# Running sums of a depthwise convolution in PSUM instead of SBUF, and the next block's index arithmetic between the two pairs of channel tiles

## What was changed

The four taps of a channel tile no longer accumulate in the SBUF tile `u`, but in a half of the PSUM bank `po` (the bank of the products by pixel), which has room for two tiles at a time. ScalarE's SiLU reads that half and writes `u`. Tiles 2 and 3 reuse the halves of tiles 0 and 1, so their first tap waits for the SiLUs of these two, and the SiLUs wait for both tiles of a pair. VectorE's work of `indices` and `next_block`, so far at the end of the phase, moves between the two pairs.

```diff
+        def tap_sum(m):
+            return po[:, m % 2 * 256:m % 2 * 256 + CHUNK]
...
                         for m in range(MT):
-                            act.wait_ge(s_u, START + MT * c + m + 1)
-                            act.activation(u[:, m, :], u[:, m, :], ACT.Silu, bias=held.cb[:, m:m + 1]
+                            act.wait_ge(s_u, START + MT * c + m // 2 * 2 + 2)
+                            act.wait_ge(s_ops, START + c)
+                            act.activation(u[:, m, :], tap_sum(m), ACT.Silu, bias=held.cb[:, m:m + 1]
                                            ).then_inc(s_us, 1)
...
                             dve.wait_ge(s_xb, START + MT * c + m + 1)
-                            dve.wait_ge(s_ops, START + c)
-                            dve.tensor_scalar(u[:, m, :], src, held.cw[:, m, j:j + 1], None, ALU.mult
+                            if m < 2:
+                                dve.wait_ge(s_ob, START + c)
+                            else:
+                                dve.wait_ge(s_us, START + MT * c + 2)
+                            dve.tensor_scalar(tap_sum(m), src, held.cw[:, m, j:j + 1], None, ALU.mult
                                               ).then_inc(s_tap, 1)
                         else:
...
-                            dve.scalar_tensor_tensor(out=u[:, m, :], in0=src, scalar=held.cw[:, m, j:j + 1],
-                                                     in1=u[:, m, :], op0=ALU.mult, op1=ALU.add
+                            dve.scalar_tensor_tensor(out=tap_sum(m), in0=src, scalar=held.cw[:, m, j:j + 1],
+                                                     in1=tap_sum(m), op0=ALU.mult, op1=ALU.add
                                                      ).then_inc(s_tap if j else s_u, 1)
...
                     if before:
+                        if after:
+                            dve.wait_ge(s_yp, START + a + 1)
                         taps(c, (0, 1))
+                    indices(n + 1, g)
+                    if g:
+                        next_block(n + 1)
+                    if before:
                         taps(c, (2, 3))
                         dve.wait_ge(s_u, START + MT * (c + 1))
                         dve.tensor_copy(xb[:, :, 0:HALO], xb[:, :, CHUNK:CHUNK + HALO]).then_inc(s_hal, 1)
                         gate(c)
-                    indices(n + 1, g)
-                    if g:
-                        next_block(n + 1)
```

## The computation

```python
x = x + _L0_conv_ref(_gn(x), ...)     # 1x1 conv, offsets by a 3x3 conv, bilinear samples at 9 offsets, 3x3 depthwise, 1x1
x = x + _L1_conv_ref(_gn(x), ...)

# in layer 0, for each of 4 groups
Ia, Ib, Ic, Id = gather(y0, x0), gather(y1, x0), gather(y0, x1), gather(y1, x1)
interp = wa * Ia + wb * Ib + wc * Ic + wd * Id

# layer 1
xz = einsum('blc,dc->bld', x_flat, W_in)
x_branch, z_branch = split(xz, 2)
u = depthwise_conv(x_branch, conv_w, padding=(3, 0))      # 4 taps, 512 channels
u = silu(u + conv_b)
y = 4 * u * silu(z_branch)                                # y1 + y2 + y3 + y4 are four times u
out = einsum('bld,cd->blc', y, W_out)
```

## Where the time went without the edit

| what | value |
|---|---|
| time, median of 3 runs | 13719.2 us |
| the profiled execution's own time | 13711.36 us |
| its span in the profile | 13709.7 us |
| GpSimd busy | 9893.7 us (72%) |
| VectorE busy | 9819.6 us (72%) |
| TensorE matmuls busy | 10202.0 us (74%) |
| ScalarE busy | 2474.2 us (18%) |
| 16 DMA engines moved | 1761.23 MB, mean 128 GB/s |

### One profiled run, no edit

One profiled execution on the slowest core, in us unless ns is written; L12 is line 12 of the kernel. 1 busy time (PEld: TensorE's weight loads), 2 busy tenths in 40 slices (PEclk: granted clock), 3 DMA queues, 4 the chain that ended last, 5 costly groups with the idle time before them and its releaser, 6 DMA issues. The chain is left out here.

```text
span 13709.7 us, 156799 instructions
## 1 busy us (share of the span) xinstructions
PE 10202.0 (74%) x53635; PEld 6110.5 (45%) x53635; DVE 9819.6 (72%) x8962; ACT 2474.2 (18%) x5377; POOL 9893.7 (72%) x10419
## 2 busy tenths in 40 slices
PE   5666666666777777787787787777777777777779
PEld 3333333333444444444444444444444444444447
DVE  6666666666777777777777777777777777777765
ACT  2111111111121111111111111111111111111124
POOL 5777777777777777777777777777777777777740
PEclk8888888888888888888888888888888888888889
DMA  6444444444444444444444444444433433333321
GB/s 207 137 139 138 142 139 137 139 134 124 134 132 131 133 131 133 131 132 131 127 131 133 131 133 131 134 131 133 129 118 119 122 118 122 119 121 119 122 80 44
DMA packets 1048590, 1761.23 MB, mean 128 GB/s; under 512 B 425040, under 2 KB 687536, under 8 KB 1048368
## 3 DMA queue, kind: packets, MB, share of 16 engines
q0 software_dynamic: 500352, 1369.06, 32.8%
q1 hardware_dynamic: 466480, 324.39, 8.3%
q10 hardware_dynamic: 81664, 66.54, 1.5%
HBM read 1569.15 MB, written 190.05 MB: 128 GB/s over the span
## 5 line engine op out<-in xcount | busy, mean ns | idle before, releaser
L609 POOL DMA_INDIRECT b_room<-table,b_idx x10368 | 9849.3, 950 | 3240.1 <-issue 3239.2
L1146 DVE TENSOR_REDUCE b_samp<-b_room 128x1152 f32<-128x4608 f32 x576 | 4658.3, 8087 | 658.6 <-PE b_ptr L839 607.2
L855 PE MATMUL b_pcv<-b_room,held_wf 128*64 128x380 f32 (+1 forms) x28416 | 4505.7, 478 | 0.0
L1141 DVE TENSOR_TENSOR b_room<-b_room,b_pwt 128x4608 f32<-128x4608 f32 x576 | 2852.1, 4952 | 1303.3 <-DMA b_room<-table,b_idx 1234.9
L839 PE MATMUL b_ptr<-held_ident,b_samp 128*128 128x128 f32 x5184 | 1153.6, 374 | 3320.2 <-DVE b_samp L1146 3251.8
L855 PEld LDWEIGHTS b_pcv<-b_room,held_wf 128*64 128x64 f32 x28416 | 2004.5, 137 | 2477.0 <-issue 2476.6
L839 PEld LDWEIGHTS b_ptr<-held_ident,b_samp 128*128 128x128 f32 x5184 | 785.1, 187 | 3721.2 <-issue 1982.6
L630 ACT ACTIVATE b_room<-b_ptr 128x384 f32<-128x384 f32 x1728 | 820.9, 489 | 8071.7 <-PE b_ptr L839 8021.4
L849 PE MATMUL b_pcv<-b_room,held_wf 128*128 128x380 f32 (+2 forms) x3552 | 1208.1, 496 | 35.4 <-DVE b_x L1155 17.8
L1184 DVE TENSOR_SCALAR b_side<-b_side,held_cw 128x192 f32<-128x192 f32 x576 | 191.5, 333 | 1173.9 <-ACT b_side L651 1169.3
L849 PEld LDWEIGHTS b_pcv<-b_room,held_wf 128*128 128x128 f32 x3552 | 689.1, 199 | 471.8 <-issue 64.7
(11 more groups left out here) (133 smaller groups left out, 5167.3 us busy)
## 6 DMA issues: line engine op xcount, KB each, us to landing
b_room<-table,b_idx POOLq DMA_INDIRECT x10368
b_ywin<-y_t SPq DMA_DIRECT2D x96, 576.0 KB
table<-b_yp SPq DMA_DIRECT2D x576, 96.0 KB
b_side<-x_t SPq DMA_DIRECT2D x281, 192.0 KB, 2.9
b_xres<-x_t SPq DMA_DIRECT2D x192, 192.0 KB
x_t<-b_x SPq DMA_DIRECT2D x192, 192.0 KB
b_xx<-x_t SPq DMA_DIRECT2D x144, 192.0 KB
y_t<-b_ych ACTq DMA_DIRECT2D x144, 192.0 KB, 2.4
```

What stands on the lines that cost most here:

```text
L609: pool.indirect_dma_start(out=corners[q][:, t, :], out_offset=None, in_=rows, in_offset=bass.IndirectOffsetOnAxis(ap=idx[g][:, q, t:t + 1] ...
L855: mm = pe.matmul(dst[h * CG:(h + 1) * CG, :, cols], held.wf[:, g, 4 * h + j, 3 * dy + dx, :], src, start=False, stop=a == len(order) - 1 a ...
L1141: dve.tensor_tensor(v, v, bc(wt[g][:, q, :, :, :].rearrange("p t x y -> p (t x y)").unsqueeze(2), [P, 4 * SLOTS, CG]), ALU.mult).then_inc( ...
L1146: dve.tensor_reduce(samp[:], corners[q].rearrange("p t (k c) -> p t c k", k=4), AXIS.X, ALU.add).then_inc(s_samp[g][q], 1)
```

## On the chip

The edit hardly moved the run time (-0.18%).

The kernel after takes 13698.0 us (median of 20 runs, 13694.03 to 13700.2), the kernel before 13722.26 us on the same chip (median of 20 runs). Two of those 20, at 22692.24 and 26485.7 us, stand apart and do not enter the ratio; the other 18 took 13716.92 to 13727.29 us. The ratio is 0.9982 with a 95% interval of [0.9975, 0.9988]: 24.3 us or 0.18% faster.

A forecast was written before the change was run, and what follows sets the result against it. GpSimd's stream of 10368 gathers, 0.95 us each plus 0.30 us of issue, was taken to bound images 0 to 3. From 13719 us, some 15 us saved at the taps gave 13704 us, range 13680 to 13724 us.

The forecast's parts named there:

- The tap's share of the gathers' delay: Gathers beside VectorE's taps, images 1 to 3: taps carry about 0.6 of the 40 us, or 24 us.
- an upper bound of 40 us: Gathers in phases with taps: 0.0052 us longer each than in image 0, the most taps, SiLU and gate together cost.
- some 15 us of the 24: Taps' running sum in PSUM, inputs still read in SBUF: some 15 us of the taps' 24 us taken as saved.
- The feared way to the other side: VectorE's stretched phase releases corner buffers late, GpSimd waits 0.3 us in each of 144 phases: 43 us, 13762 us; slower 0.05.

The follow-up runs named there:

- run 33: Not a label but a count: the unchanged kernel before, run 33 times beside the four follow-up kernels; median 13739.22 us.

## Review

### Why the prediction was right, and which of its terms was too small

The main cause: GpSimd's gathers set the time of images 0 to 3, and VectorE's taps held them up, above all by multiply-adds whose two tensor inputs both lay in SBUF. With the running sum in PSUM only one input is left there, the gathers beside multiply-adds keep their plain length (187 of them were 59 ns longer on average before, 206 not at all after), and the kernel takes 13698.0 instead of 13722.3 us. Moving the second input to PSUM and nothing else took the kernel from 13739.2 to 13722.1 us in a later session; keeping it in SBUF while the result went to PSUM left it at 13751.1 us.

The gathers are the bound. The prediction read this from 10368 gathers of 0.95 us and 0.30 us of issue with 0.9 us of waiting for VectorE. The runs bear it out: with the sums in PSUM but the index arithmetic at its old place, VectorE waited 157.7 us in front of the taps for ScalarE's SiLUs, which the kernel before does not show, and the whole gain was there nevertheless (13716.1 against 13739.2 us). VectorE's products (the first tap of each tile) became slower by the change (333 to 419 ns) while the kernel became faster.

The new order won nothing. The prediction said so, since neither the indices nor the gate lies on the path. With the order changed alone the kernel took 13747.5 against 13739.2 us, a ratio of 1.0005 [0.9996, 1.0014].

The tap's share of the gathers' delay. The prediction set an upper bound of 40 us, by comparing a gather's length in image 0, without taps, with that in image 1, and gave the taps 24 us of it by the gathers of one phase. Windows in all four images give 38.9 us before and 13.0 us after (the excess: what the gathers of images 1 to 3 take above the length that a gather has in image 0), so 26 us went, and the timed gain is 24.3 us. By all gathers of images 1 to 3 the taps' share was 27.5 us. The 24 us were sized nearly right, with some luck: they rest on five gathers of one phase, and what a tap adds to a single gather varies from nothing to 0.25 us.

The step that was too small is the next one: "some 15 us of the 24" were taken as saved, because the taps still read their inputs in SBUF. There was no row behind this. The runs showed that a multiply-add with one input in SBUF costs the gathers nothing that can be seen: with only the second input moved to PSUM, the 188 gathers beside multiply-adds alone were no longer than the median of image 0, and neither were those beside multiply-adds and products in the kernel after. The taps' whole share was saved, not 15 of 24: the timed gain is 24.3 us. The difference of 9 us between the two is partly hidden in the forecast, since the kernel before took 13722.3 us in the comparison and not the 13719 us from which the 15 were taken off; so 13704 us came out only 6 us too long, within the range of 13680 to 13724 us.

The Trainium skill, "SBUF — State Buffer", section "Who interferes with whom", states that a VectorE instruction with two SBUF inputs contends with a GpSimd instruction that reads SBUF, and that one with at most one SBUF input, outside the two-port modes, does not contend. The gathers take their lists of indices from SBUF (the tile `b_idx` in their rows), and the trace agrees: the excess is 40.7 us with the second input in SBUF and 15.5 us with it in PSUM. The same section lists the tensor-scalar operation among those that can take a two-port mode. The trace agrees so far as a product took 338 ns from SBUF to SBUF and 419 ns into PSUM, and a gather beside two of the former took 1.01 us; the mode itself no run shows.

The feared way to the other side, samples that release their buffers late, did not come about: GpSimd's wait for them is 1.5 us after, against 0.9 us before.

The excess that is left, 12 to 13 us, lies beside the gate, whose two inputs both lie in SBUF: in the kernel after the 147 gathers beside the gate and no tap are 10.5 us longer in all. No run moved an input of the gate, so what this would give back stays open.

### What to carry to other kernels

Where GpSimd's indirect gathers set the time, look at the gathers that run beside each kind of VectorE instruction: here those beside multiply-adds with two SBUF inputs were the longer ones, and moving one of the inputs into PSUM gave the time back even though VectorE itself got slower. A reordering on an engine for which the bound engine waited 0.9 us in all won nothing here. When an effect is a few nanoseconds an instruction, compare it with a stretch of the same execution that lacks the suspect, here image 0.

### What the hardware showed that was not expected

The same gathers of image 0 took 0.9460 to 0.9465 us on average in three of the six profiled executions and 0.9485 to 0.9490 us in the other three; 0.0025 us times 10368 is some 26 us. The kernel with the order changed alone ran 13717.7 us in its profiled execution, with 0.946 us, and 13747.5 us in the median. The kernel before, run 33 times beside it, took 13714.6 us once and 13735.0 to 13744.5 us in the other 32. What sets the level is not known, and only one execution of each kernel was profiled.

The delay of one gather by a multiply-add with both inputs in SBUF varies: in one phase, with the sums written to PSUM and the second input in SBUF, three gathers beside multiply-adds took 1.18, 0.97 and 1.01 us, where a gather without one took 0.95 us. The index arithmetic does the same on a small scale: in image 0, where no tap runs, some 170 gathers beside it were 2 us longer in all, single ones by up to 0.1 us.
